# Layer 1 of a two-layer graph network: destination one-hots by two ScalarE activations in place of one VectorE comparison

## What was changed

For each group the four destination one-hots (`onehot_w`, 128 x 512 f32) were one VectorE comparison of the column number with each edge's local destination. They are now made by ScalarE: for each of the four tiles |local - column| with the local destination as the per-partition bias, then, over all 512 columns at once, max(0, 1 - that). A new semaphore, `distance_ready`, stands between the two steps. On ScalarE the work for group n stands after the index cast of group n + 1 and ahead of the next copies of types. On VectorE it stood between the second and the third addition of sums.

```diff
+        distance_ready = sem("distance_ready")
...
+            def onehots(i, q):
+                n = i * 2 + (q + 1)
+                act.wait_ge(summed1, n * UNROLL)
+                local = rec_col(i, q, 0)
+                for s in range(UNROLL):
+                    away = act.activation(onehot_w[q][:, s * P:(s + 1) * P], iota_free[:, :], ACT.Abs,
+                                          bias=local[:, s:s + 1], scale=-1.0)
+                away.then_inc(distance_ready, 1)
+                act.wait_ge(distance_ready, n)
+                act.activation(onehot_w[q][:, :], onehot_w[q][:, :], ACT.Relu, bias=1.0, scale=-1.0
+                               ).then_inc(onehot1_ready, 1)
+
             type_columns(0, 0, True)
             indices1(0, 0, True)
             type_columns(0, 1, True)
             copy_types(0, 1, True)
             indices1(0, 1, True)
+            onehots(0, 0)
             with act.Fori(1, PAIRS) as i:
                 for q in range(2):
                     type_columns(i, q, False)
                     copy_types(1 - q, i * 2 + q, False)
                     indices1(i, q, False)
+                    if q:
+                        onehots(i, 0)
+                    else:
+                        onehots(i - 1, 1)
             copy_types(1, G, False)
+            onehots(PAIRS - 1, 1)
...
-            def onehots(i, q):
-                n = i * 2 + (q + 1)
-                dve.wait_ge(summed1, n * UNROLL)
-                dve.tensor_tensor(tiles(onehot_w[q][:, :], UNROLL), every(iota_free[:, :]), bcast(field(i, q, 0)),
-                                  ALU.is_equal).then_inc(onehot1_ready, 1)
...
-            onehots(0, 0)
...
-                    following = None if last and q else (i, 1) if q == 0 else (i + 1, 0)
                     products(i, q)
                     if not last:
                         type_onehots(q, i * 2 + (q + 3))
-                    add_sums1(i, q, cols, range(SUM_BANKS))
-                    if following:
-                        onehots(*following)
-                    add_sums1(i, q, cols, range(SUM_BANKS, UNROLL))
+                    add_sums1(i, q, cols, range(UNROLL))
```

## The program it belongs to

```python
edge_index = jnp.stack([src, dst])
x = _layernorm(x + _L0_gnn_ref(x, edge_weight, edge_index))
# _L1_gnn_ref(h = x, ...)
h_src = h_hc[src]
r_uv = r_hc[edge_type]                          # 500 relations x 256
m = clifford_linear(h_src * r_uv, msg_w, msg_b)
gate = sigmoid(r_uv @ gate_w.T + gate_b)
m = m * gate * norm                             # norm = (deg_src[src] * deg_dst[dst]) ** -0.5
h_agg = segment_sum(m, dst, num_segments=num_nodes)
h_out = clifford_linear(h_hc + h_agg, upd_w, upd_b)
x = _layernorm(x + h_out)
```

## The kernel as it stood

| | before |
|---|---|
| median of three runs | 3902.23 us |
| profiled execution: its own time | 3897.96 us |
| profiled execution: span of the trace | 3896.1 us |
| PE busy | 2926.5 us (75%) |
| DVE busy | 2741.7 us (70%) |
| ACT busy | 1447.4 us (37%) |
| POOL busy | 2673.5 us (69%) |
| layer 1's edge stage (L595 gathers) | 2599.7 to 3781.8 us |
| L1300, the comparison, 128x512 f32 | 220 times, 685 ns median |

### Its profile

One profiled execution on the slowest core, in us unless ns is written; L12 is line 12 of the kernel. 1 busy time (PEld: TensorE's weight loads), 2 busy tenths in 40 slices (PEclk: granted clock), 3 DMA queues, 4 the chain that ended last, 5 costly groups with the idle time before them and its releaser, 6 DMA issues.

```text
span 3896.1 us, 97565 instructions
## 1 busy us (share of the span) xinstructions
PE 2926.5 (75%) x23072; PEld 2514.7 (65%) x23073; DVE 2741.7 (70%) x8907; ACT 1447.4 (37%) x5396; POOL 2673.5 (69%) x2662
## 2 busy tenths in 40 slices
PE   1799999999998677777777777666676666766665
PEld 0688888888887566666666666555555555555544
DVE  7666666666665666666666666587778878788768
ACT  5465656565665444444444444331111111111103
POOL 2577777777777777777777777227777777777750
PEclk9899999999999999999999999789999999999988
DMA  4233333333322444445444445436566666566672
GB/s 115 71 105 105 105 105 105 105 106 105 105 104 98 131 133 133 132 130 137 136 133 134 130 134 134 66 99 172 167 169 180 172 172 179 169 178 175 170 135 66
DMA packets 375746, 506.40 MB, mean 130 GB/s; under 512 B 186609, under 2 KB 234297, under 8 KB 375597
## 3 DMA queue, kind: packets, MB, share of 16 engines
q0 software_dynamic: 98736, 234.36, 24.5%
q1 hardware_dynamic: 213625, 184.56, 16.5%
q10 hardware_dynamic: 63360, 87.21, 6.2%
HBM read 345.52 MB, written 160.33 MB: 130 GB/s over the span
## 4 chain that ended last, share of the span: by engine, by line
issue 23%; SPq 16%; DVE 16%; POOL 16%; DMA 12%; PE 9%; DVEq 4%; ACT 2%; ACTq 1%; POOLq 0%
POOL ring L576 13%; SPq L435 9%; SPq L385 6%; DMA records<-edge_records 5%; DVE acc L1332 4%; DMA ring<-scaled_nodes,gather_idx 3%; DVE ring L1307 3%; DMA ring<-in_x_dram,gather_idx 3%; DVE onehot_w L1300 2%; POOL rows_by_source L561 2%; PE bank L1489 2%; PE bank L1678 2%; DVEq L385 2%; DVE product L1323 2%; PE bank L1559 1%
## 5 line engine op out<-in xcount | busy, mean ns | idle before, releaser
L595 POOL DMA_INDIRECT ring<-scaled_nodes,gather_idx x880 | 875.5, 995 | 436.9 <-issue 426.0
L576 POOL DMA_INDIRECT ring<-in_x_dram,gather_idx x880 | 910.0, 1034 | 295.9 <-issue 273.9
L561 POOL DMA_INDIRECT rows_by_source<-ring,scatter_idx x880 | 866.7, 985 | 306.7 <-issue 217.4
L1489 PE MATMUL bank<-rel_parts,acc 125*128 125x258 bf16 x7920 | 961.7, 274 | 3.3 <-ACT product L647 3.3
L1489 PEld LDWEIGHTS bank<-rel_parts,acc 125*128 125x128 bf16 x7920 | 775.7, 98 | 112.2 <-issue 3.8
L1678 PE MATMUL bank<-product,onehot_w 128*128 128x257 f32 x1760 | 503.2, 410 | 370.1 <-DVE product L1318 361.5
L1678 PEld LDWEIGHTS bank<-product,onehot_w 128*128 128x128 f32 x1760 | 315.8, 200 | 466.0 <-issue 433.8
L1478 PE MATMUL bank<-ident,type_col 128*128 128x128 f32 x1320 | 255.7, 303 | 373.8 <-ACT type_col L634 373.8
L1172 DVE TENSOR_TENSOR acc<-acc,bank 128x129 f32 x880 | 255.6, 291 | 341.4 <-PE bank L1550 254.3
L1478 PEld LDWEIGHTS bank<-ident,type_col 128*128 128x128 f32 x1320 | 182.5, 191 | 437.4 <-ACT type_col L634 435.5
L1332 DVE TENSOR_TENSOR acc<-acc,bank 128x257 f32 x880 | 372.7, 423 | 117.1 <-PE bank L1678 40.8
(11 more groups left out here) (221 smaller groups left out, 4452.0 us busy)
## 6 DMA issues: line engine op xcount, KB each, us to landing
ring<-early_relation_rows SPq DMA_DIRECT2D x220, 387.0 KB
ring<-rows_by_source SPq DMA_DIRECT2D x220, 325.0 KB
early_relation_rows<-product ACTq DMA_DIRECT2D x220, 258.0 KB
early_relation_rows<-product ACTq DMA_DIRECT2D x220, 129.0 KB
records<-edge_records SPq DMA_DIRECT2D x880, 2.0 KB
rows_by_source<-ring,scatter_idx POOLq DMA_INDIRECT x880
ring<-in_x_dram,gather_idx POOLq DMA_INDIRECT x880
ring<-scaled_nodes,gather_idx POOLq DMA_INDIRECT x880
```

Of the source, the lines that this page charges most:

```text
L561: pool.indirect_dma_start(row_dram, bass.IndirectOffsetOnAxis(ap=scatter_idx[m][:, s:s + 1], axis=0), out_rows[m][:, s * W0:(s + 1) * W0], ...
L576: pool.indirect_dma_start(xg[q][:, s * H:(s + 1) * H], None, x_halves, bass.IndirectOffsetOnAxis(ap=gather_idx[q][:, s:s + 1], axis=0)).th ...
L595: pool.indirect_dma_start(hg[q][:, s * W1:(s + 1) * W1], None, h_dram, bass.IndirectOffsetOnAxis(ap=gather_idx[q][:, s:s + 1], axis=0)).th ...
L1489: mm = pe.matmul(banks[t][:, 0:W1], early_onehot[q][:, c0:c0 + P], rel_part[part][:, k * W1:(k + 1) * W1], start=(part == 0 and k == 0), s ...
```

## Timing with the edit

The edit cost 1.7% of the run time.

The changed kernel takes 3968.02 us, the median of three runs (3966.53 to 3974.93), against 3902.23 us before: a ratio of 1.017 with a 95% interval of 1.0147 to 1.0193. It is 66 us slower.

A forecast was written before the change was run, and what follows sets the result against it. It took GpSimd's back-to-back gathers and VectorE's round of about 5.1 us as two near limits. A loss of 0.3 us over 220 groups, 66 us, less some 8 us for less GpSimd pressure, led to 3960 us, range 3900 to 4020.

The forecast's parts named there:

- The sign and the cause: Second layer's edge stage: slower, chance 0.78, as new one-hots stand before the type copy that releases VectorE's type comparison.
- the one that was given 0.10: Outcome for the whole kernel's time: the same as before, chance 0.10, beside 0.12 for faster.
- VectorE's relief: VectorE's edge stage loses the 0.68 us comparison 220 times: 4.24 to 3.56 us a group, up to 150 us if VectorE alone bound.
- The activations: ScalarE's new one-hots: four at 390 ns, 1.56 us, plus 0.75 us for Relu; about 2.4 us with waits.
- The prediction's 3.3 us: On ScalarE, the type copy would end some 3.3 us after a gather's landing instead of 0.86 us.
- The slack of 1.1 us: Between VectorE's products ending and the gather reusing their buffer: about 1.1 us that products could slip without holding GpSimd.
- The charge of 0.3 us a group: GpSimd waits for products late by 0.6 us beyond the slack; half charged, 0.3 us a group, 66 us over 220.
- The way to the other side: Rival: ScalarE's activations take 1.5 us together, lag stays inside the slack, VectorE's relief counts, about 3880 us; faster had chance 0.12.
- Less pressure on GpSimd, 8 us: GpSimd in the edge stage: some 8 us gained from less pressure where VectorE is quiet.

## Looking back

### Why the prediction was right, and which of its steps were not

The prediction was 3960 us, and 3968 us was measured, against 3902 before. The sign and the cause were forecast and are shown: the new one-hots delay the type copy. The size came out partly by luck, as several terms were wrong and balanced one another. Both the forecast (1.5% above the time before) and the measured 1.7% are below 2%; counting less than 2% as the same, the outcome is the one that was given 0.10, and not "slower" with 0.78, although it is slower clear of noise.

**The cause: the order of work on ScalarE.** After a gather lands, ScalarE has to copy the spread edge types to SBUF, and VectorE's type comparison waits for that copy. The change put five activations ahead of it, and the copy ended 2.4 us or more after the landing (2.51 in the median group), where it was 0.54 to 0.86. VectorE then idled 59.3 us between 2800 and 3600 us for it, a wait that the kernel before doesn't have. With the ScalarE one-hots kept and only moved behind the type copy, the kernel took 3905 us where the kernel before took 3893: a ratio of 1.0034 in place of 1.017. The 0.34% that stay are of the size of what leaving the comparison out costs by itself (0.53%, next paragraph), and open in part like it. The other way round, the same five activations writing to a scratch area in the kernel before, with nothing else changed, cost 82 us (3975 against 3893). ScalarE had idle time for the work, 37% busy as it was. What it didn't have was idle time ahead of the type copy.

**VectorE's relief: wrong, it was worth nothing while the copy was on time.** The prediction took the comparison's 0.68 us in full off the way from the type comparison to the next products (4.24 to 3.56 us). With the comparison left out, and all waits as before, the kernel took 3911 us against 3890: slower by 0.53% (0.33 to 0.74%). VectorE's wait for TensorE's sums rose from 0.12 to 0.83 us a group, by as much as the comparison had taken. The comparison stood between the second and the third addition of sums, and the third sum is at the end of a TensorE chain (two sums, types spread, relation rows, third sum) that sets when it is there. The comparison filled a hole. Why the kernel even gets slower is open in part. The trace has the gap before the products in every other group at 0.25 us instead of 0.19, and 22 of 170 groups, instead of 16, in which the stretch from the type comparison to the last addition takes more than 4 us. A group's mean goes from 5.34 to 5.40 us, 13 of the 20 us. With the copy late, leaving the comparison out may have saved a little: 64 us above the kernel before without it and 82 us with it, at intervals that just overlap (1.0143 to 1.0202 and 1.0191 to 1.0231).

**The activations: priced 0.4 us too long.** The prediction took 4 x 0.39 us for the absolute differences and 0.75 for the second pass, 2.3 us. The trace has 1.28 us for the four and 0.63 for the other, 1.9 us. A record of 390 ns is right for each, but the four overlap: 1.28 us for four is 0.30 us more for each after the first. The Trainium skill, "ScalarE: Activation LUTs", section "What ACT_TABLE_LOAD costs", says that activations back to back overlap by about 93 ns, and by this trace they do (4 x 390 - 1280 = 280 ns, 93 for each of three borders). The prediction's 3.3 us from the landing to the end of the copy was 2.51 us in the median group. Besides the 0.4 us, it had added 0.1 us for waits, and it counted in full the 0.86 us that the old way took in one group. Of these, 0.29 us was idle time of ScalarE, and in the changed kernel the same copy follows the activations without idle time. The row in the kernel before:

```profile
3227.43 0.19 ACT L821 COPY type_col<-records 128x1 f32 x1 [0.29 <-issue]
```

A quarter of the groups has over 3.4 us (the mean is 2.94), as there ScalarE also waited for TensorE's sums of an earlier group.

**The slack of 1.1 us: wrong, there was next to none.** The prediction read the time from the end of the products to the start of the gather that reuses their buffer as slack, from one group. But in 54% of the groups of the kernel before, that distance is 0.80 to 0.81 us, and in no run was it less: it is the time from the products' semaphore to the gather, and a gather at that distance has been waiting. The traces bear this out. From the start of a group's fourth gather to the start of the next group's first it is 1.26 us in the groups with a longer distance, as from one gather to the next within a group; in those at 0.80 to 0.81 us it is 0.21 us more in the mean. So in half of the groups GpSimd was already held by the products, if briefly. In the changed kernel it is 71% of the groups, by 0.7 us in the mean. Three lines of the timeline of the changed kernel show how such a wait looks:

```profile
3251.85 1.50 POOL L596 DMA_INDIRECT ring<-scaled_nodes,gather_idx  x1 [0.31 <-issue]
...
3252.44 0.41 DVE L1336 TENSOR_TENSOR product<-ring,bank 128x257 f32<-128x257 f32 x1
...
3253.66 0.99 POOL L596 DMA_INDIRECT ring<-scaled_nodes,gather_idx  x1 [0.31 <-issue]
```

The last gather of a group has a record of 1.50 us, where most have 0.95, and the first gather of the next follows 0.81 us after the products' end at 3252.85. The idle time in front of it is the usual 0.31 us, put down to "issue", and nothing in the row names the products. In the changed kernel the mean record of a group's fourth gather grew from 1.03 to 1.11 us, and the gap before the first gather from 0.34 to 0.65 us.

**The charge of 0.3 us a group: the mechanism is seen, the size was luck.** The prediction had GpSimd wait for late products, and charged 0.3 us a group for it. A group takes 5.34 us before (not the 5.1 of the prediction) and 5.64 after. On GpSimd's side, the step from the fourth gather to the next group's first grew from 1.37 to 1.75 us, 0.38 us or 84 us over 220 groups, and the three steps between the four gathers shrank from 3.97 to 3.89, 0.08 us. On VectorE's side, the wait for the type copy adds 0.48 us (-0.08 to 0.40), and what follows it takes 0.18 us less (3.57 to 3.39). The likely reason for the latter, not tested by itself, is that TensorE has already done the first sums when the comparison is late and part of its chain is out of the way; in the kernels without the comparison, too, that piece is 3.61 us with the copy on time and 3.37 with it late. Both sides give 0.30 us. As either engine waits for the other in a ring, the rows don't say which of them carries it. But the working led to 0.3 us by luck. Charging half of the excess was a guess, and with the copy's measured 2.51 us the prediction's own sum is 2.51 + 3.56 = 6.07 us after a landing, 1.0 us behind the next one and inside its slack of 1.1 us: no loss at all. The delay cost what it did because the relief and the slack that the sum counted on weren't there.

**TensorE's clock: a part that the prediction didn't have.** In the edge stage the trace of the kernel before grants TensorE the lower of its two levels, 1.2 GHz in place of 2.4, for 87 us, and that of the changed kernel for 147 us. The groups that no such stretch touches take 5.24 us in the mean before (149 of 170) and 5.43 after (141 of 170): 0.19 of the 0.30 us. The other 0.11 us, about a third of the loss, lies in the groups that one touches, 21 of 6.03 us before and 29 of 6.66 after. In the kernel without the comparison and all waits as before it is 30 groups, and there the untouched ones take 5.26 us, almost as before. Whether the lower level made those groups long, or came along with groups that were long already, no run separates.

**The way to the other side: not taken.** The prediction's rival was that with activations of 1.5 us together VectorE's relief would count and the time fall to about 3880 us. They took 1.9 us, and even with no delay of the type copy, as the one-hots stood behind it, the kernel took 3905 us against 3893 before. Short activations would not have made the change a gain.

**Less pressure on GpSimd, 8 us: seen in the rows, of no use.** The second gather of a group took 1.02 us in the mean before and 0.96 after. Before, it overlapped VectorE's comparison in 86 of 170 groups and took 1.08 us there, against 0.95 in the other 84. A group's first gather overlapped it in 158 of the 170 and kept its 0.95 us. The Trainium skill, "SBUF — State Buffer", section "SBUF: two separate sides", has a VectorE operation with two SBUF inputs and a GpSimd operation that reads SBUF exclude one another at a shared pair of ports; this trace agrees in so far as the longer records go away with the comparison. That is 0.06 x 220 = 13 us of GpSimd's time. But with the comparison left out and nothing in its place the kernel was not faster: the step from a group's fourth gather to the next first grew instead.

**A rival that the prediction didn't name, waits between ScalarE and TensorE: not needed.** In the changed kernel ScalarE waits 66.6 us between 2800 and 3600 us for TensorE's sums before it may overwrite a one-hot, and TensorE 53.0 us for the new one-hots. A kernel without either wait, with the late type copy and without the comparison, took 1.0173 times the kernel before (1.0143 to 1.0202), the change 1.017. Their share is zero within about 15 us, and the late copy accounts for most of the rest: with the comparison left out it is the step from 1.0053 to 1.0173.

### What to carry to other kernels

Work moved to an engine that is idle most of the time still delays what stands behind it in that engine's queue. Put it behind the short instruction that another engine waits for: here the place alone was worth 1.3% of the time (1.017 against 1.0034 times the kernel before). Before taking credit for work removed from a busy engine, look at what the next instruction on it waits for; if that comes from another engine at a fixed time, the removed work becomes a wait of the same length, as 0.68 us became 0.71 here. The distance between a release and what it releases is slack only beyond the smallest such distance in the trace, and one group is not enough to read it from: here the group shown had 1.12 us, and half of the groups had 0.80.

### What was not expected of the hardware

- The form of TensorE's wait matters. With TensorE's wait for the one-hots against the constant 2, its first sum began 0.13 us after the product (median of 170 groups, in both kernels built so); against a value that rises with the loop, 0.24 us, also where that value was always reached. The two kernels, both without the comparison, differ in that wait and one increment ahead of the loop: 3871 us (0.9942 of the kernel before) and 3911 us (1.0053). That is 39 us, 0.18 us a group, more than the 0.11 us that the start of the sums shows. In the groups in which TensorE stayed at 2.4 GHz the two traces differ by 0.12 us (5.14 and 5.26 us). The rest lies in the groups touched by a stretch at 1.2 GHz, 11 of 170 and 30 of 170.
- A wait of GpSimd before an indirect DMA shows in part as a longer record of the indirect DMA ahead of it (1.50 us in the rows above, where 0.95 is usual), not as idle time with a releaser.
- A second activation function in each group cost no table load: the changed kernel's trace has the same three loads as before, all ahead of this stage.
